# A register load moved ahead of a unit's second products, in a two-layer mixture-of-experts kernel

## The chip, the cores and the metric

The kernel runs on one core of a Trainium2 chip. The metric is the device time of one execution, in microseconds (us).

## What is computed

Two layers follow each other on x of shape (8, 128, 24, 24). Each adds a convolution block on the channel-normalized x and then, for the 4608 tokens of 128 channels, a mixture of eight experts of which each token uses the best two. The part that the change touches is the second half of each layer:

```python
def _L0_ffn_ref(x, gate_w, gate_b, w1, b1, w2, b2):
    ...
    raw_weights = jax.nn.softmax(gate_logits, axis=-1)
    top_w, top_idx = jax.lax.top_k(raw_weights, TOP_K)
    one_hot = jax.nn.one_hot(top_idx, E, dtype=flat_x.dtype)
    gate_output = (one_hot * top_w[..., None]).sum(axis=-2)
    h = jax.nn.gelu(jnp.einsum('td,edh->teh', flat_x, w1) + b1, approximate=False)
    expert_out = jnp.einsum('teh,ehd->ted', h, w2) + b2
    combined = jnp.einsum('ted,te->td', expert_out, gate_output)
```

(T = 4608 tokens, D = 128, H = 512 hidden, E = 8; `_L1_ffn_ref` is the same with other weights.)

## The kernel before

The tokens are sorted by the pair of experts that they use and cut into 36 tiles of 128. A **unit** is one tile with one expert; a layer has `UNITS` = 99 of them, at run time in an order that a table says. `tab_ex`, a row in on-chip memory, has for each unit the column of the expert's weights and the column of the tile's tokens. Engines read it into registers, four units (eight values) at a time, with `table_values` (line 292, one TENSOR_LOAD); TensorE does so in `units(u)`, VectorE reads a table of its own (`tab_ga`) in the same way.

For each unit TensorE makes:

- in `hidden(u)` the **first products**: twelve matmuls of 128x128 (lines 1522 to 1524: high and low halves of weights and tokens in 16 bits) that fill one bank with the 128x512 hidden values. Ahead of them stand register operations that work out addresses from the loaded values (lines 1513 and 1516) and waits for `xt_copied` and `gelu_ready` (line 1519 is one of them).
- in `output(u)` the **second products**: thirteen matmuls (line 1537 the bias, 1541, 1542 and 1545), with two register operations ahead (lines 1531 and 1533) and three waits: `acc_done`, `hhi_ready` ahead of the first of line 1541 and `hlo_ready` ahead of the first of line 1545.
- in `turn(i)`, once for two units, two transposes (line 1505) of a tile that a gather has brought in, with its own waits (line 1503 is one).

Between the two, ScalarE makes the gelu (line 706) and its high half (713), and VectorE the low half (`low`, line 1196); VectorE then adds the unit's result to the accumulator (`add_y`, line 1205). It also copies the transposed tile (1190, 1191). The first products run three units ahead of the second ones. Behind the loop TensorE's further work waits for `acc_done` of the last unit. All orders are written out by hand; each engine goes through its instructions in the order of the code. A TensorE instruction is first issued by the engine's sequencer, which also carries out the register operations and the TENSOR_LOAD, and is executed later; the difference is the sequencer's lead.

The loop over the units is this, and in the kernel before a load for units u+3 to u+6 stands directly ahead of the first products that use it:

Of the kernel before, what the change touches and what calls it, by code (L numbers as in the profile page):

```python
# [55 lines left out]
UNITS = TOPK * NT + NCLS - 1  # L56
# [8 lines left out]
def metaformer_kernel(nc, t, out):  # L65
# [5 lines left out]
    with ExitStack() as ctx:  # L71
# [217 lines left out]
        def table_values(engine, table, u, most, most_first):  # L289

            n = min(4, NU - u)
            _, values = nc.values_load_multi_w_load_instructions(
                table[0:1, 2 * u:2 * (u + n)], engines=[engine], min_val=0, max_val=most,
                skip_runtime_bounds_check_because="the table's entries are clamped to this range")
            first = [nc.s_assert_within(x, 0, most_first, skip_runtime_bounds_check_because=
                                        "the table's entries are clamped to this range") for x in values[0::2]]
            return first, values[1::2]
# [24 lines left out]
        def tile_of(u):  # L322

            return min(u // TOPK, NT - 1)
# [1007 lines left out]
        def _(pe):  # L1332
# [165 lines left out]
            def experts(l):  # L1498

                def turn(i):  # L1500
                    pe.wait_ge(gathered[i % LAND], 16 * (l * (NT // LAND) + i // LAND + 1))
                    if i >= 2:
                        pe.wait_ge(xt_copied[l], i - 1)
                    for k in range(2):
                        ins = tr(bank_xt[i % 2][:].bitcast(F16)[:, k * P:(k + 1) * P],
                                 land[:, i % LAND, k * C // 2:(k + 1) * C // 2].bitcast(F16), ident16[:])
                    ins.then_inc(xt_ready[l], 1)

                def hidden(u):
                    xhi, xlo = xt[:, bass.ds(x_of[u], P)], xt[:, bass.ds(x_of[u] + P, P)]  # L1510
                    hi = [w[:, bass.ds(e_of[u], P)] for w in w1hi[l]]
                    lo = [w[:, bass.ds(e_of[u], P)] for w in w1lo[l]]
                    pe.lower_ap(xhi)
                    pe.lower_ap(xlo)
                    for w in hi + lo:
                        pe.lower_ap(w, for_matmul_weights=True)
                    pe.wait_ge(xt_copied[l], tile_of(u) + 1)
                    if u >= 4:
                        pe.wait_ge(gelu_ready[l], u - 3)
                    for c in range(FC):  # L1520
                        hv = bank_h[u % 4][:, c * P:(c + 1) * P]
                        mm(hv, hi[c], xhi, start=True, stop=False)  # L1522
                        mm(hv, hi[c], xlo, start=False, stop=False)  # L1523
                        ins = mm(hv, lo[c], xhi, start=False, stop=True)  # L1524
                    ins.then_inc(h_ready[l], 1)

                def output(u):
                    bias = pick3x[:, bass.ds(e_of[u], P)]
                    hi = [w[:, bass.ds(e_of[u], C)] for w in w2hi[l]]
                    lo = [w[:, bass.ds(e_of[u], C)] for w in w2lo[l]]  # L1530
                    pe.lower_ap(bias, for_matmul_weights=True)
                    for w in hi + lo:
                        pe.lower_ap(w)
                    if u >= 2:
                        pe.wait_ge(acc_done[l], u - 1)
                    yv = bank_y[u % 2][:, 0:C]
                    mm(yv, bias, b2s[:, l], start=True, stop=False)  # L1537
                    pe.wait_ge(hhi_ready[l], u + 1)
                    for c in range(FC):
                        h = ring_hhi[:, u % 3, c * P:(c + 1) * P]  # L1540
                        mm(yv, h, hi[c], start=False, stop=False)  # L1541
                        mm(yv, h, lo[c], start=False, stop=False)  # L1542
                    pe.wait_ge(hlo_ready[l], u + 1)
                    for c in range(FC):
                        ins = mm(yv, ring_hlo[:, u % 3, c * P:(c + 1) * P], hi[c], start=False, stop=(c == FC - 1))  # L1545
                    ins.then_inc(y_ready[l], 1)

                e_of, x_of = {}, {}

                def units(u):  # L1550
                    for k, (e, x) in enumerate(zip(*table_values(ENG.PE, tab_ex, u, (NT - 1) * 2 * P, (E - 1) * P))):
                        e_of[u + k], x_of[u + k] = e, x

                turn(0)
                pe.wait_ge(table_ready, 4 * (l + 1))
                pe.wait_ge(pick_ready, 4)
                pe.wait_ge(bias_ready, 3)
                pe.wait_ge(w2_ready[l], (FC, W2_PIECES)[l])
                units(0)
                hidden(0)  # L1560
                hidden(1)
                turn(1)
                hidden(2)
                turn(2)
                for u in range(UNITS):
                    if u % 2 == 0 and u // 2 + 3 < NT:
                        turn(u // 2 + 3)
                    if u + 3 < UNITS:
                        if (u + 3) % 4 == 0:
                            units(u + 3)  # L1570
                        hidden(u + 3)
                    output(u)

            def norm_tokens():
# [65 lines left out]
            invert(0)  # L1640
            pe.wait_ge(w1lo_ready[0], E)
            experts(0)
            pe.wait_ge(acc_done[0], UNITS)
            prepare_1()
# [7 lines left out]
            rank_tokens(1)  # L1652
            invert(1)
            experts(1)
            for u in range(NGRP):
                pe.wait_ge(sum_ready[1], u // GPB + 1)
# [34 lines left out]
```

## Time and profile before

| | us |
|---|---|
| median of 3 runs | 603.74 (603.67 to 604.54) |
| span of the profiled execution, first to last instruction | 601.8 |
| TensorE matmuls busy | 473.5 (79%) |
| TensorE weight loads busy | 415.6 (69%) |
| VectorE busy | 443.5 (74%) |
| ScalarE busy | 381.6 (63%) |
| GpSimd busy | 198.1 (33%) |

The profiled execution is known by its span; its own time, with what lies ahead of the first instruction and behind the last, is not listed apart. The median of the runs is 1.9 us above that span. In the profile PE is a matmul, PEld a weight load (each matmul has one), PEldq an instruction of TensorE's sequencer, DVE VectorE, ACT ScalarE, POOL GpSimd. Matmuls are pipelined: one is shown with some 0.22 us though the next one starts 0.056 us behind it, so a hole in the stream is read from starts, or from the idle time of the weight loads. The expert stages run from 138 to 293 us and from 430 to 581 us of the span.

### The profile page before, as it was taken

To read this page: it belongs to the slowest core of one execution; us is meant where nothing else is said; L and a number is where in the kernel's file an instruction comes from. 1 tells how busy PE (TensorE), PEld (TensorE's weight loads), DVE (VectorE), ACT (ScalarE), POOL (GpSimd) and SP (SyncE) were. 2 spreads that over 40 slices of the span, in tenths; PEclk is the share of its full clock that TensorE was granted. 3 is DMA by queue.
4 is the path that set the end of the run, shared out by engine and by line. 5 is a ranking of instruction groups with operands and counts; after the bars stand their busy time and mean duration, and the time that the engine had idled before them with its cause. 6 is when DMAs were issued, how large, how long until landed. Compare 5 with 4: busy or idle time off the path is not lost.

```text
span 601.8 us, 16646 instructions
## 1 busy us (share of the span) xinstructions
PE 473.5 (79%) x6007; PEld 415.6 (69%) x6007; DVE 443.5 (74%) x1179; ACT 381.6 (63%) x708; POOL 198.1 (33%) x296
## 2 busy tenths in 40 slices
PE   4997993357999999998955696710599999999964
PEld 2576670126999999998634476600499999999963
DVE  3799758994777777777579479699577777776743
ACT  1354777714787878775557566494177777777743
POOL 9200000017445784433310000000554387744330
PEclk9998996557999999998976597955599999999987
DMA  9953231231111110040220000013211111100019
GB/s 177 257 192 81 63 101 40 83 88 43 27 25 35 49 48 29 26 168 19 87 90 1 1 1 0 2 42 109 49 31 25 26 44 47 45 24 24 29 31 306
DMA packets 37665, 38.61 MB, mean 64 GB/s; under 512 B 5350, under 2 KB 28084, under 8 KB 37588
## 3 DMA queue, kind: packets, MB, share of 16 engines
q1 hardware_dynamic: 31796, 27.69, 16.1%
q0 software_dynamic: 5056, 9.76, 5.9%
q8 instruction: 52, 0.85, 0.6%
q10 hardware_dynamic: 736, 0.11, 0.2%
q14 instruction: 25, 0.20, 0.1%
HBM read 23.09 MB, written 12.09 MB: 58 GB/s over the span
## 4 chain that ended last, share of the span: by engine, by line
PE 64%; DVE 24%; ACT 5%; issue 3%; DMA 2%; SPq 0%; POOL 0%; DVEq 0%; POOLq 0%; ACTq 0%
PE bank L1522 9%; PE bank L1523 7%; PE bank L1524 7%; PE bank L1545 7%; PE bank L1541 7%; PE bank L1542 7%; PE bank L1602 3%; PE bank L1445 3%; PE bank L1537 2%; PE bank L1476 2%; DVE slab_b L1120 2%; DVE rows L1043 2%; DVE slab_c L970 2%; PE bank L1402 1%; DVE sums L988 1%
## 5 line engine op out<-in xcount | busy, mean ns | idle before, releaser
L706 ACT ACTIVATE slab_c<-bank 128x512 f32<-128x512 f32 x198 | 118.2, 597 | 100.0 <-PE bank L1524 96.0
L502 POOL DMA_INDIRECT land<-routed,inv x72 | 76.9, 1068 | 285.5 <-DVE inv L1137 231.4
L1522 PE MATMUL bank<-slab_b,w1hi 128*128 x792 | 146.5, 222 | 8.2 <-DVE slab_b L1191 5.5
L1524 PE MATMUL bank<-slab_b,w1lo 128*128 x792 | 146.6, 223 | 0.0
L1523 PE MATMUL bank<-slab_b,w1hi 128*128 x792 | 146.6, 223 | 0.0
L1196 DVE SCALAR_TENSOR_TENSOR slab_c<-slab_c 128x512 f16<-128x512 f32 x198 | 136.0, 687 | 5.4 <-issue 5.1
L713 ACT ACTIVATE slab_c<-slab_c 128x512 f16<-128x512 f32 x198 | 122.8, 621 | 0.0
L1205 DVE SCALAR_TENSOR_TENSOR slab_a<-bank,gates,slab_a 128x128 f32 x198 | 69.2, 349 | 61.7 <-PE bank L1545 60.8
L508 POOL DMA_INDIRECT expert_out<-slab_a,inv x72 | 85.0, 1180 | 87.7 <-DVE slab_a L1205 86.1
L1541 PE MATMUL bank<-w2hi,slab_c 128*128 x792 | 110.4, 220 | 0.0
L1542 PE MATMUL bank<-w2lo,slab_c 128*128 x792 | 110.3, 220 | 0.0
L1522 PEld LDWEIGHTS bank<-slab_b,w1hi 128*128 x792 | 78.7, 99 | 15.6 <-DVE slab_b L1191 7.4
L1524 PEld LDWEIGHTS bank<-slab_b,w1lo 128*128 x792 | 78.9, 100 | 0.0
L1545 PE MATMUL bank<-w2hi,slab_c 128*128 x792 | 76.9, 220 | 2.5 <-DVE slab_c L1196 2.5
L1523 PEld LDWEIGHTS bank<-slab_b,w1hi 128*128 x792 | 78.8, 99 | 0.0
L1541 PEld LDWEIGHTS bank<-w2hi,slab_c 128*128 128x128 f16 x792 | 77.9, 98 | 0.0
L1542 PEld LDWEIGHTS bank<-w2lo,slab_c 128*128 128x128 f16 x792 | 77.8, 98 | 0.0
L1545 PEld LDWEIGHTS bank<-w2hi,slab_c 128*128 128x128 f16 x792 | 52.6, 98 | 3.2 <-DVE slab_c L1196 3.1
L1537 PE MATMUL bank<-b2s,pick3x 128*128 128x128 bf16 x198 | 43.6, 220 | 0.0
L643 ACT ACTIVATE orelu<-slab_t,shift,rstd 128x128 f32<-128x128 f32 x72 | 28.5, 479 | 9.0 <-DVE rows L1043 6.9
L1445 PE MATMUL bank<-turned,slab_a 128*128 128x136 f32 x144 | 25.9, 298 | 7.6 <-ACT slab_c L771 5.9
L1445 PEld LDWEIGHTS bank<-turned,slab_a 128*128 128x128 f32 x144 | 21.6, 202 | 9.3 <-DVE slab_a L1290 6.2
(267 smaller groups left out, 785.8 us busy)
## 6 DMA issues: line engine op xcount, KB each, us to landing
routed<-rows SPq DMA_DIRECT2D x8, 612.0 KB, 3.6
slab_c<-expert_out SPq DMA_DIRECT2D x8, 576.0 KB, 5.8
slab_b<-in_x_dram SPq DMA_DIRECT2D x8, 288.0 KB, 7.3
slab_a<-in_x_dram SPq DMA_DIRECT2D x4, 576.0 KB, 8.5
slab_d<-slab_c SPq DMA_DIRECT2D x32, 72.0 KB, 2.0
slab_d<-in_L_ffn_w_dram SPq DMA_DIRECT2D x1, 2048.0 KB, 8.4
out_dram<-slab_a SPq DMA_DIRECT2D x3, 576.0 KB, 2.9
land<-routed,inv POOLq DMA_INDIRECT x72, 2.7
```

Of the source, the lines that this page charges most:

```text
L502: pool.indirect_dma_start(land[:, i % LAND, :], None, routed[l], bass.IndirectOffsetOnAxis(ap=inv[:, i:i + 1], axis=0))\
L508: pool.indirect_dma_start(expert_out[l], bass.IndirectOffsetOnAxis(ap=inv[:, m:m + 1], axis=0), acc[:, m * P:(m + 1) * P], None).then_inc( ...
L706: nc.scalar.activation(ring_h[:, u % 3, :], bank_h[u % 4][:], ACT.Gelu, scale=1.0 / (XS * WS_))\
L713: nc.scalar.activation(ring_hhi[:, u % 3, :], ring_h[:, u % 3, :], ACT.Copy, scale=HS)\
L1196: STT(out=ring_hlo[:, u % 3, :], in0=ring_h[:, u % 3, :], scalar=HS, in1=ring_hhi[:, u % 3, :], op0=ALU.mult, op1=ALU.subtract).then_inc(h ...
L1205: STT(out=at, in0=bank_y[u % 2][:, 0:C], scalar=gates[:, bass.ds(g, 1)], in1=at, op0=ALU.mult, op1=ALU.add).then_inc(acc_done[l], 1)
L1522: mm(hv, hi[c], xhi, start=True, stop=False)
L1523: mm(hv, hi[c], xlo, start=False, stop=False)
L1524: ins = mm(hv, lo[c], xhi, start=False, stop=True)
L1541: mm(yv, h, hi[c], start=False, stop=False)
L1542: mm(yv, h, lo[c], start=False, stop=False)
L1545: ins = mm(yv, ring_hlo[:, u % 3, c * P:(c + 1) * P], hi[c], start=False, stop=(c == FC - 1))
```

## The change

The load for four units is moved from directly ahead of `hidden(u + 3)` to a place one step earlier: behind `hidden(u + 3)` and ahead of `output(u)` in the round before. It loads the same values in the same number of loads.

```diff
@@ -1566,9 +1566,9 @@
                     if u % 2 == 0 and u // 2 + 3 < NT:
                         turn(u // 2 + 3)
                     if u + 3 < UNITS:
-                        if (u + 3) % 4 == 0:
-                            units(u + 3)
                         hidden(u + 3)
+                        if (u + 4) % 4 == 0 and u + 4 < UNITS:
+                            units(u + 4)
                     output(u)
```

On TensorE, at the first of these loads of layer 0, there stands before (L1545 ends the second products of unit 0, L1522 begins the first products of unit 4; ISA is a register operation):

```order
L1545 MATMUL bank<-w2hi_2,slab_c 128x128
L1545 MATMUL bank<-w2hi_3,slab_c 128x128
L292 TENSOR_LOAD tab_ex
L1513 ISA
L1516 ISA x2
L1522 MATMUL bank<-slab_b,w1hi_0 128x128 [waits gelu_ready0,xt_copied0]
```

The load is directly ahead of the register operations that use what it brings.

On TensorE, in the changed kernel, there stands at the load's new place (L1524 ends the first products of unit 3, L1537 begins the second products of unit 0):

```order
L1523 MATMUL bank<-slab_b,w1hi_3 128x128
L1524 MATMUL bank<-slab_b,w1lo_3 128x128
L292 TENSOR_LOAD tab_ex
L1531 ISA
L1533 ISA
L1537 MATMUL bank<-b2s,pick3x 128x128 [waits acc_done0]
L1541 MATMUL bank<-w2hi_0,slab_c 128x128 [waits hhi_ready0]
```

And at the load's old place there stands now:

```order
L1545 MATMUL bank<-w2hi_2,slab_c 128x128
L1545 MATMUL bank<-w2hi_3,slab_c 128x128
L1513 ISA
L1516 ISA x2
L1522 MATMUL bank<-slab_b,w1hi_0 128x128 [waits gelu_ready0,xt_copied0]
```

The load has moved over thirteen matmuls and two register operations; nothing else moves, on this engine or on another. It happens 24 times in each layer; the load for units 0 to 3, ahead of the loop, stays.

## Rows read from the trace of the kernel before

**Rows 1.** The page: TensorE's matmuls, and the granted clock in 40 slices.
```profile
PE 473.5 (79%) x6007; PEld 415.6 (69%) x6007; DVE 443.5 (74%) x1179; ACT 381.6 (63%) x708; POOL 198.1 (33%) x296
...
PEclk9998996557999999998976597955599999999987
```

**Rows 2.** Busy time by stretch of the expert stages, with granted clock and DMA.
```profile
core 0: us, PE busy (x) PEld busy (x) DVE busy (x) ACT busy (x) POOL busy (x), PEclk, DMA share, GB/s
143.30:270.00 126.70, 125.20 (x2190) 122.39 (x2188) 95.78 (x254) 99.76 (x187) 69.72 (x85) 1.00 0.17 50
270.00:279.70 9.70, 7.66 (x104) 7.22 (x101) 7.77 (x21) 4.70 (x9) 2.47 (x2) 0.82 0.07 22
...
436.50:580.00 143.50, 142.40 (x2486) 139.15 (x2484) 103.58 (x262) 108.26 (x195) 78.12 (x92) 1.00 0.12 32
```

**Rows 3.** Line 292 in 150:272 and in 443:577: ns min/median/max, first and last start.
```profile
L292 PEldq TENSOR_LOAD <-tab_ex x21: 587/588/602, 150.6 to 269.4; - x21
...
L292 PEldq TENSOR_LOAD <-tab_ex x23: 587/590/593, 443.3 to 573.4; - x23
```

**Rows 4.** Timeline of TensorE about one load: start, us, what (x4: first of four).
```profile
210.73 0.22 PE L1524 MATMUL bank<-slab_b,w1lo 128*128 x1
...
211.29 0.39 PE L1545 MATMUL bank<-w2hi,slab_c 128*128 x4
211.66 0.22 PE L1522 MATMUL bank<-slab_b,w1hi 128*128 x1
```

**Rows 5.** TensorE's sequencer about the same load, line by line: ns, start.
```profile
L1531 PEldq FUSED_REGOPS  x1: 74/74/74, 209.8 to 209.8; - x1
...
L292 PEldq TENSOR_LOAD <-tab_ex x1: 593/593/593, 210.5 to 210.5; - x1
...
L1513 PEldq FUSED_REGOPS  x1: 74/74/74, 211.2 to 211.2; - x1
...
L1531 PEldq FUSED_REGOPS  x1: 74/74/74, 211.7 to 211.7; - x1
...
L1533 PEldq FUSED_REGOPS  x1: 51/51/51, 211.9 to 211.9; - x1
```

**Rows 6.** Groups: weight loads of line 1522 in 148:272, 281:290, 443:577; last the idle.
```profile
L1522 PEld LDWEIGHTS bank<-slab_b,w1hi 128*128 x333 | 32.5, 98 | 3.6 <-issue 2.3
...
L1522 PEld LDWEIGHTS bank<-slab_b,w1hi 128*128 x24 | 2.3, 98 | 0.1
...
L1522 PEld LDWEIGHTS bank<-slab_b,w1hi 128*128 x363 | 35.4, 98 | 3.7 <-issue 2.0
```

**Rows 7.** Timeline of TensorE about the load before that one.
```profile
205.28 0.39 PE L1545 MATMUL bank<-w2hi,slab_c 128*128 x4
...
205.68 0.10 PEld L1522 LDWEIGHTS bank<-slab_b,w1hi 128*128 x1 [0.19 <-issue]
205.71 0.22 PE L1522 MATMUL bank<-slab_b,w1hi 128*128 x1
```

**Rows 8.** Timeline of TensorE at the first moved load of each layer.
```profile
144.68 0.39 PE L1545 MATMUL bank<-w2hi,slab_c 128*128 x4
145.76 0.22 PE L1522 MATMUL bank<-slab_b,w1hi 128*128 x1 [0.69 <-ACT slab_c L706]
...
437.66 0.39 PE L1545 MATMUL bank<-w2hi,slab_c 128*128 x4
438.46 0.22 PE L1522 MATMUL bank<-slab_b,w1hi 128*128 x1 [0.41 <-issue]
```

**Rows 9.** Timeline of VectorE behind its own load, and TensorE's use of the result.
```profile
199.04 0.17 DVE L1190 COPY gates<-land 128x8 f32<-128x8 f32 x1 [0.31 <-issue]
...
199.32 0.68 DVE L1196 SCALAR_TENSOR_TENSOR slab_c<-slab_c 128x512 f16<-128x512 f32 x1
...
200.87 0.39 PE L1545 MATMUL bank<-w2hi,slab_c 128*128 x4
...
201.42 0.35 DVE L1205 SCALAR_TENSOR_TENSOR slab_a<-bank,gates,slab_a 128x128 f32 x1 [0.55 <-PE bank L1545]
```

## The prediction

> **What bounds the kernel now.** I read the page first, then the expert stages as stretches, then single loads in the timelines.
>
> On the page TensorE's matmuls are the busiest engine, and the granted clock is high in the two blocks of slices that are the expert stages [rows 1]. By stretch, matmuls are busy 125.2 of 126.7 us in the clean part of layer 0 and 142.4 of 143.5 us in that of layer 1, at a granted clock of 1.00, which is the 2.4 GHz level; VectorE is busy 95.8 and 103.6 us, ScalarE 99.8 and 108.3 [rows 2]. There TensorE sets the pace, and what it loses is on the path to the end: the work behind a layer's experts waits for the last unit (`acc_done` at 99). Between 270 and 279.7 us VectorE does another piece of work, TensorE is short of it, and the clock falls to a mean of 0.82 after the pause; this stretch is limited by VectorE.
>
> A shown matmul time hides small holes, so the holes are read from starts. Four L1545 matmuls take 0.39 us with 0.22 for the last: they follow each other by 0.056 us, as the ten from 210.73 to 211.29 do [rows 4]. The last of the four then starts at about 211.46, and the next would be due at 211.51. It starts at 211.66: a hole of 0.15 us. That place is a load. In the one before it the last starts at 205.45, the next at 205.71: a hole of 0.20, and the weight load shows 0.19 of idle put down to "issue", so to no semaphore [rows 7].
>
> The sequencer's rows say why [rows 5]. The TENSOR_LOAD starts at 210.5, when the second products of the unit are already issued: the last of them executes at 211.46, so the sequencer's **lead** is 0.93 us of matmuls, some 17 of them. The load takes 0.593, and the first register operation behind it (L1513) is at 211.2, 0.66 after its start. From there to the first matmul at 211.66 pass another 0.47 us for three register operations and a wait. Load and register operations together are 1.13 us; the lead, with the pitch of the next matmul, covers 0.98. The rest, 0.15, is the hole.
>
> How often: 21 loads in the first window and 23 in the second [rows 3], and one in 281:290. Idle of the L1522 weight loads in these windows is 3.6, 0.1 and 3.7 us [rows 6], 7.4 in all, or 0.164 a load. This idle is short of the hole by some 0.02, since a weight load (0.10) lasts longer than the pitch (0.19 beside 0.20 to 0.21 [rows 7]); with 45 x 0.02 the holes are 8.3 us. The first moved load of each layer costs more, since the lead was short: 145.76 minus 144.85 minus 0.056 is 0.85, and 438.46 minus 437.83 minus 0.056 is 0.57 [rows 8], together 1.4. One more load of the 48 lies in the VectorE-bound stretch and costs nothing. So at most 8.3 + 1.4 = 9.7 us hang on this place.
>
> **The change, step by step.** Removed: the load between second and first products. What stays there is L1513 to the first product, 0.47 us, under a lead that must then exceed about 0.41.
>
> Added: the same load behind the first products, ahead of two register operations, then thirteen products. No DMA moves, and the number of loads stays. The lead at the new place is in the rows: L1531 starts at 209.8, as soon as the first products are issued, and the last of these executes at 210.73 [rows 4, 5]. That is 0.93 again, the same cover of 0.98.
>
> The new work under it: 0.66 for the load to the next instruction, then L1531, L1533 and the issue of the bias product. Before, these always stand under cover, so their cost with an empty queue is bounded. Below: the bare durations, 0.074 + 0.051 = 0.125 [rows 5]. Above: the whole 0.47 that the longer preparation of the first products takes. I take 0.25: L1531 to L1533 is between 0.1 and 0.2 after a load [rows 5], and issue adds about 0.1; it has two of the longer preparation's four instructions. Sum 0.66 + 0.25 = **0.91 against 0.98**: no hole, 0.07 to spare. At the lower bound 0.79; at the upper 1.13, today's hole in a new place and no gain.
>
> Then the lead is nearly gone, so the next step counts. The thirteen second products take 13 x 0.056 = 0.73 us to execute; after a load the sequencer issues twelve first products within 0.1 us or little more (211.66 to L1531 at 211.7 [rows 4, 5]). So when it comes to L1513 it is some 0.6 ahead, and 0.47 fits. Behind that come two more units without a load, in which today's lead also recovers to 0.93 before the next one.
>
> Waits behind the load: the products wait for `acc_done`, `hhi_ready` and `hlo_ready`, now 0.66 later on the sequencer, which makes those of the same unit less urgent. The next unit's come earlier, relative to the data, by the hole that goes. VectorE's low half there starts at 199.32 and lasts 0.68, so it is there at 200.00; the matmuls that use it execute at 200.87 [rows 9], and would at some 200.7. The sequencer may stop there for 0.1 or 0.2 us; 0.7 us of queued matmuls cover it. VectorE itself waits 0.55 us for TensorE in this cycle [rows 9]; it can follow a cycle shorter by 0.2.
>
> Not every load will fit. There are places where the register operations take longer than usual (holes are 0.15 at one load and 0.20 at the next), and the spare is only 0.07. I put 0.05 us on two loads in five (18 of 45), 0.9 us, as an estimate. At the first load of each layer the sequencer still stops for the first low half, and then has 0.47 to do under a shorter lead of some 0.25 (four products): I take 1.2 of the 1.4.
>
> Sum: 8.3 + 1.2 - 0.9 = **8.6 us** off the profiled span of 601.8, which gives 593.2. The median of the runs is 1.9 above the span, and I expect the same distance: 603.74 - 8.6 = **595.1 us**.
>
> A rule that speaks against this change: the Trainium skill, "TensorE: Matmul & The Clock Gate", opening table (engine queue depth), gives TensorE a queue of 64 instructions. With a weight load for each matmul that would be 32 matmuls, a lead of 32 x 0.056 = 1.8 us by its figure, and 1.13 us would never have shown. The trace does not bear it out here: at the load 17 matmuls (34 instructions) are ahead, and the holes are there.
>
> **The rivals.**
>
> (a) The hole moves only in part: the two register operations with an empty queue, or a stall of the instruction stream behind a load, cost 0.35 rather than 0.25, and half of the 8.3 stays, with 0.5 won at the two early loads. For it: the small spare of 0.07. Against: it takes twice the usual time of these operations. 603.74 - 4.2 - 0.5 = 599.0. Chance 0.08.
>
> (b) No change. Either VectorE takes over: its own load keeps it idle 0.31 us per cycle [rows 9], and a shorter cycle would make TensorE wait for the low half; against this is its idle of 0.55 and its busy share of 76% [rows 2]. Or the load is not what makes the hole: another wait that ends at the same time takes the same 0.15 to 0.2 whatever the order, as it would if the queue held 32 matmuls. For this speaks only that the profile says "issue" without naming the load; against it that holes and loads come together, 45 times. 603.7. Chance 0.05 for the first, 0.02 for the second.
>
> The second half of (b) is the case in which the skill's queue depth holds.
>
> (c) Slower: at the new place the lead is short. Directly behind a load it is: L1531 at 211.7, last first product at 211.66 + 11 x 0.056 = 212.28, a lead of 0.56 [rows 4, 5]. If the three units between loads did not restore it, because `hlo_ready` holds the sequencer in the denser cycle, the load would come 0.91 - 0.62 = 0.29 too late against 0.18 today (8.3 / 45): 45 x 0.11 = 5.0 us more, 608.7. It decides where the lead at the load falls under 0.91 - 0.18 - 0.056 = 0.67. Against it: in the rows it is back at 0.93 three units later. Chance 0.04.
>
> That the change doesn't do what it says is excluded by the order of the instructions. That the sequencer goes on while a load is in flight would only make the forecast safer, by up to the 0.9 set aside: 594.2.
>
> **How the numbers follow.** The forecast has 0.81; the time is 595.1. Its own range is 594.0 (all 9.7 gained) to 597 (three times the remainder set aside). To hold 8 in 10 it reaches a little into (a): 593.8 to 598.5. A measurement of this kernel tells some 0.2%, 1.2 us, from no change. Faster by more: 0.81 + 0.08 = 0.89. Within: (b), 0.07. Slower: (c), 0.04.
>
> **What would show it.** In the changed profile: loads still of 0.59 us, 0.7 us earlier in the cycle; L1522's weight loads with idle near 0 in the same windows, instead of 7.4; idle of L1537's weight loads, the new place, under 1 us (rival (a): some 4; (c): over 10); loads some 0.18 us closer together; the granted clock 1.00 in both stages; and the time between the expert stages unchanged. If L1537 or L1545 shows the 7 us, or if VectorE's L1196 is named as what TensorE waits for, the prediction is wrong.

## The result

The changed kernel takes **593.16 us** (median of 5 runs, 592.22 to 594.83) against 603.74 (603.47 to 604.54): a ratio of 0.9832, interval 0.9811 to 0.9852. Two later comparisons of the same kernel gave 594.48 (0.984, 0.9806 to 0.9874) and 594.34 (0.9836, 0.9811 to 0.986). The forecast was 595.1, a ratio of 0.9857, with a range from 593.8: the first median lies 0.6 us under it, the two later ones inside it. The direction was right, and so was the place of the loss; a term of the sum and the range's lower end were wrong.

Busy time of the changed kernel by stretch, clean part of layer 0, the pause, and layer 1 (answers to [rows 2]):

```profile
core 0: us, PE busy (x) PEld busy (x) DVE busy (x) ACT busy (x) POOL busy (x), PEclk, DMA share, GB/s
143.30:267.00 123.70, 123.67 (x2213) 123.44 (x2211) 96.67 (x255) 100.82 (x189) 70.34 (x86) 1.00 0.18 51
267.00:276.00 9.00, 6.84 (x120) 6.52 (x118) 7.90 (x22) 5.03 (x11) 2.95 (x3) 1.00 0.05 17
...
430.20:571.00 140.80, 140.29 (x2505) 139.69 (x2502) 105.17 (x266) 108.49 (x195) 78.81 (x93) 1.00 0.12 33
```

Weight loads are now busy 123.44 of 123.70 us in layer 0's clean part; before it was 122.39 of 126.70. The second line is the surprise: around the pause of TensorE the granted clock is 1.00, which is the upper of its two levels, 2.4 GHz, where before it was 0.82.

The load of the changed kernel in the clean parts, 20 and 23 times, and the groups of weight loads ahead of which a hole (a gap in the stream of matmuls) would stand, in the same windows (148:264 and 436:571; answers to [rows 3, 6]; the last number is the idle time before them):

```profile
L292 PEldq TENSOR_LOAD <-tab_ex x20: 587/591/606, 149.8 to 259.1; - x20
...
L1522 PEld LDWEIGHTS bank<-slab_b,w1hi 128*128 x323 | 31.6, 98 | 0.0
L1537 PEld LDWEIGHTS bank<-b2s,pick3x 128*128 x80 | 7.8, 98 | 0.0
...
L292 PEldq TENSOR_LOAD <-tab_ex x23: 587/589/612, 435.7 to 561.9; - x23
...
L1522 PEld LDWEIGHTS bank<-slab_b,w1hi 128*128 x368 | 36.0, 98 | 0.0
L1537 PEld LDWEIGHTS bank<-b2s,pick3x 128*128 x95 | 9.3, 98 | 0.1
```

The idle time, 7.4 us at 45 loads before, is 0.0 at the old place and 0.1 at the new one for these 43 loads; a load lasts as long as before. One of them in the sequencer's rows (first window 207.75:208.85) and in TensorE's timeline (answers to [rows 4, 5]):

```profile
L292 PEldq TENSOR_LOAD <-tab_ex x1: 592/592/592, 207.8 to 207.8; - x1
L1531 PEldq FUSED_REGOPS  x1: 74/74/74, 208.5 to 208.5; - x1
L1533 PEldq FUSED_REGOPS  x1: 51/51/51, 208.6 to 208.6; - x1
L1513 PEldq FUSED_REGOPS  x1: 74/74/74, 208.8 to 208.8; - x1
```

```profile
208.68 0.22 PE L1524 MATMUL bank<-slab_b,w1lo 128*128 x1
208.74 0.22 PE L1537 MATMUL bank<-b2s,pick3x 128*128 128x128 bf16 x1
...
209.24 0.39 PE L1545 MATMUL bank<-w2hi,slab_c 128*128 x4
209.46 0.22 PE L1522 MATMUL bank<-slab_b,w1hi 128*128 x1
```

When the sequencer goes on behind the load, at 208.5, there are 0.2 us of first products still to come; the bias product follows at the pitch of 0.056, and at 208.8 the sequencer has issued the thirteen second products, 0.6 us ahead of the last of them at 209.41.

**Where the time went**, from starts in the two timelines. Layer 0 from the first L1545 to the first L920 (VectorE's block that causes the pause): 144.68 to 270.97 is 126.29; now 145.16 to 267.09, 121.92. From the first L1545 behind the pause to VectorE's addition of unit 95: 275.11 to 290.33 is 15.22; now 271.22 to 284.67, 13.45. Layer 1 from the first L1545 to the end of the last addition: 437.66 to 582.20 is 144.54; now 431.29 to 571.33, 140.04. That is 4.4 + 1.8 + 4.5, some 10.6 us, and the span (601.8 to 591.1) is 10.7 shorter; elsewhere some differences nearly cancel (layer 0's first L1545 comes 0.5 us later, from unit 95 to layer 1's first L1545 it takes 0.7 less, and behind the last addition 0.2 more). The middle 1.8 us hold one load (0.15); the rest, 1.6, is a faster clock there, which the forecast did not have.

### The profile page after: what moved, and what is told of

It is laid out like the page before. It is cut to its first block, busy times and chain, and to the rows that moved or that the text cites. A ratio compares the mean times of both kernels' runs of the same rounds, so it can differ in the third digit from the quotient of the medians.

```text
span 591.1 us, 16646 instructions
## 1 busy us (share of the span) xinstructions
PE 465.7 (79%) x6007; PEld 412.0 (70%) x6007; DVE 443.7 (75%) x1179; ACT 381.8 (65%) x708; POOL 197.6 (33%) x296
## 4 chain that ended last, share of the span: by engine, by line
PE 63%; DVE 23%; ACT 5%; SPq 3%; issue 2%; DMA 2%; POOL 0%; DVEq 0%; POOLq 0%; ACTq 0%
PE bank L1522 8%; PE bank L1523 8%; PE bank L1524 8%; PE bank L1545 7%; PE bank L1542 7%; PE bank L1541 7%; PE bank L1602 3%; PE bank L1445 2%; PE bank L1476 2%; PE bank L1537 2%; DVE slab_b L1120 2%; DVE rows L1043 2%; DVE slab_c L970 2%; SPq L347 2%; PE bank L1505 1%
## 5 line engine op out<-in xcount | busy, mean ns | idle before, releaser
L1522 PE MATMUL bank<-slab_b,w1hi 128*128 x792 | 145.7, 221 | 5.7 <-DVE slab_b L1191 5.5
L1524 PE MATMUL bank<-slab_b,w1lo 128*128 x792 | 145.7, 221 | 0.0
L1196 DVE SCALAR_TENSOR_TENSOR slab_c<-slab_c 128x512 f16<-128x512 f32 x198 | 136.0, 687 | 5.4 <-issue 5.0
L1522 PEld LDWEIGHTS bank<-slab_b,w1hi 128*128 x792 | 78.5, 99 | 7.2 <-DVE slab_b L1191 6.7
L1545 PE MATMUL bank<-w2hi,slab_c 128*128 x792 | 76.6, 219 | 2.7 <-DVE slab_c L1196 2.7
L1524 PEld LDWEIGHTS bank<-slab_b,w1lo 128*128 x792 | 78.6, 99 | 0.0
L1545 PEld LDWEIGHTS bank<-w2hi,slab_c 128*128 128x128 f16 x792 | 52.3, 98 | 3.4 <-DVE slab_c L1196 3.2
L1537 PE MATMUL bank<-b2s,pick3x 128*128 128x128 bf16 x198 | 43.4, 219 | 0.0
```

Of the source, the lines that this page charges most:

```text
L1196: STT(out=ring_hlo[:, u % 3, :], in0=ring_h[:, u % 3, :], scalar=HS, in1=ring_hhi[:, u % 3, :], op0=ALU.mult, op1=ALU.subtract).then_inc(h ...
```

## The experiments

Where an expectation speaks of theory 1 about the loads, it is the prediction's: a hole is what load and register operations take beyond the lead. The open question after the result was the clock behind the pause, where theory 1 is that the tighter stream keeps it up.

**The same two kernels again** (no edit), for the clock in other executions.

> The kernel before, once more, for a second profile of it. Theory 1 (the pause of TensorE near unit 85 of layer 0, about 2.1 us, tips the granted clock to its lower level for some 3.4 us in the kernel before, and the tighter stream of the changed kernel does not let that happen): 603.7 us, and again a stretch at a granted clock of 0.5 directly behind the pause. Rival (whether the clock falls there is chance, from one execution to the next): 603.7 us within 1 us, and the stretch may be absent.

> The changed kernel, once more. Theory 1: 593 us, no stretch at 0.5 behind the pause. Rival (chance): 592 to 595 us, the stretch may be there, and an execution that has it takes some 1.6 us more than one that has not.

> The changed kernel a third time. If the stretch at the lower clock behind the pause in layer 0 comes by chance, it comes in some looks and not in others, and the median lies between 592 and 595.5 us.

Measured 603.73 us (1.0002, 0.998 to 1.0024), 594.48 and 594.34. The stretch 266:281, with the pause in it, one line each; first the kernel before, in its second execution:

```profile
266.00:281.00 15.00, 12.94 (x198) 12.51 (x196) 10.66 (x29) 8.66 (x16) 4.56 (x4) 0.89 0.06 20
```

The changed kernel, the execution of the section above:

```profile
266.00:281.00 15.00, 12.84 (x228) 12.52 (x226) 12.30 (x31) 9.93 (x18) 4.87 (x4) 1.00 0.07 24
```

The changed kernel, a second execution:

```profile
266.00:281.00 15.00, 12.83 (x199) 12.52 (x197) 10.55 (x26) 8.63 (x17) 4.55 (x5) 0.89 0.06 20
```

The changed kernel, a third:

```profile
266.00:281.00 15.00, 12.84 (x198) 12.52 (x196) 10.76 (x28) 8.79 (x16) 4.81 (x4) 0.89 0.06 19
```

In one of three executions the changed kernel's clock stayed at its upper level, with the same pause (2.2 us from matmul to matmul, 2.1 in the kernel before); in the others it fell as before. Of the four kernels with other loads further down, which keep the pause, three show the fall and one does not. The matmuls tell the price: 228 against 199 in the same 15 us, 29 x 0.056 = 1.6 us. My theory that the tighter stream prevents the fall is refuted, and that the change raised the clock in its first execution is not shown. Chance from one execution to the next fits all of them.

The second execution shows also that the clock behind the pause is not the only thing that differs: with the fall its span is 591.4 us, against 591.1 without it in the first. Ahead of all moved loads, the first product of its layer 0 already comes 2.0 us earlier (137.43 against 139.43); in 120:130 the granted clock is 0.67 there and 0.50 in the first execution.

**Without the pause.** VectorE's nine multiplications are spread over units 66 to 82, in both kernels:

```diff
-            def prepare_1():
+            def spread_weights(k):
                 v.wait_ge(mask_ready, 2)
                 v.wait_ge(setup_act, 2)
-                for k in range(9):
...
+            def prepare_1():
                 v.wait_ge(setup_dve, 3)
...
+                    if l == 0 and 66 <= u < 84 and u % 2 == 0:
+                        spread_weights((u - 66) // 2)
```

> The kernel before, with VectorE's nine multiplications that make TensorE pause in layer 0 (line 920) taken out of their block at unit 84 and put one by one behind every second unit from 66 to 82. This removes the pause (2.1 us) and with it any fall of the clock behind it. Theory 1: 603.7 minus 2.1 minus 1.6 is 600.0 us. Rival (the clock there is chance and counts in few executions): 601 to 602 us.

> The changed kernel with the same spreading. Theory 1: only the pause goes, 593.2 minus 2 is 591 us. Rival (the clock is chance): the same gain as the spreading gives the kernel before. If VectorE's work then makes TensorE wait at other units, the gain is under 1 us in both.

Measured 601.7 us (0.9954, 0.9933 to 0.9976) and **590.82** (0.9779, 0.9745 to 0.9813), the fastest version that computes the reference. The same stretch in the changed kernel with the spreading:

```profile
266.00:281.00 15.00, 15.00 (x273) 15.00 (x271) 11.38 (x25) 12.19 (x22) 5.90 (x6) 1.00 0.09 28
```

No pause, no fall. The gain is 2.0 us on the kernel before, where theory 1 named 3.7 (600.0 us), and 3.7 on the changed one (594.48 to 590.82); these times alone would not have settled the clock. The timelines do: from the first second product of line 1545 (1549 in the kernels with the spreading) to the last addition, layer 0 takes 148.84 and 148.75 us in the two executions of the kernel before and 145.30 with the spreading, 3.5 less. In the changed kernel it takes 144.05 and 144.17 with the fall, 142.69 without it, and 140.37 with the spreading: 3.7 to 3.8 less for pause and fall, 2.3 for the pause alone. So in layer 0 the 3.7 named is there; what the time lacks to 600.0 shows in the profiled execution ahead of the edit, where layer 0's first L1545 comes 1.3 to 1.5 us later (146.15 against 144.68 and 144.86).

**Fewer products between the load and its use.** In the changed kernel the load is moved back into the second products, ahead of the last four or of the last one:

```diff
                         hidden(u + 3)
-                        if (u + 4) % 4 == 0 and u + 4 < UNITS:
-                            units(u + 4)
...
+                    if (u + 4) % 4 == 0 and u + 4 < UNITS:
+                        units(u + 4)
                     pe.wait_ge(hlo_ready[l], u + 1)
```

(for the last one: in the loop behind this wait, at `c == FC - 1`.)

> The load stands among the second products, with only four of the thirteen (line 1545 of the kernel before) behind it. Theory 1 (the hole is what load and register operations together take, 1.13 us, beyond the lead of 0.93 plus a pitch; every product issued between the two adds 0.056 to the lead and costs some 0.01 to issue): four products add 0.18, more than the 0.15 to 0.18 that lacked, so holes of 0.00 to 0.05 at the 45 loads, under 2 us in all, and 594 to 596 us. Rival A (the load must be clear of the second products as a whole, for it blocks them): holes as before, 603 us. Rival B (any place but the one directly ahead of the use does): no hole, as in the changed kernel, 593 to 594.

> The load stands ahead of the last one of the thirteen second products. Theory 1: one product adds 0.046 us, so of the mean hole of 0.18 us some 0.14 stays: 45 x 0.14 is 6 us of holes, about 601 us. Rival A: 603 to 604. Rival B: 593 to 594, no hole. Where the rows show the load and the register operations divided by one product, the price of each is seen by itself.

Measured 594.78 us (0.9837, 0.981 to 0.9863) and 602.74 (0.9979, 0.996 to 0.9998). Weight loads of L1522 in 148:264 and 444:570, first of the kernel before in its second execution:

```profile
L1522 PEld LDWEIGHTS bank<-slab_b,w1hi 128*128 x312 | 30.5, 98 | 3.2 <-issue 2.0
...
L1522 PEld LDWEIGHTS bank<-slab_b,w1hi 128*128 x341 | 33.3, 98 | 3.3 <-issue 1.6
```

With the load ahead of the last second product:

```profile
L1522 PEld LDWEIGHTS bank<-slab_b,w1hi 128*128 x312 | 30.5, 98 | 2.6 <-issue 1.5
...
L1522 PEld LDWEIGHTS bank<-slab_b,w1hi 128*128 x345 | 33.7, 98 | 2.5 <-issue 0.9
```

With it ahead of the last four:

```profile
L1522 PEld LDWEIGHTS bank<-slab_b,w1hi 128*128 x322 | 31.5, 98 | 0.3
...
L1522 PEld LDWEIGHTS bank<-slab_b,w1hi 128*128 x352 | 34.4, 98 | 0.3
```

With one product between, 5.1 / 6.5 = 0.78 of the idle is left, as forecast (0.14 / 0.18 = 0.78); the time is 1.7 us above the 601 that I named, while the profile agrees. With four, 0.6 us are left, and the time is that of the changed kernel within the intervals. So rival A (clear of all second products) and rival B (any other place) fall: what counts is how many products are issued in between. The forecast had 0.046 us for each; from starts, the mean hole of the 41 loads in these windows falls with one product from 0.188 and 0.179 (the two executions of the kernel before) to 0.139, so by 0.04 to 0.05.

**Two half loads.** Two loads of two units each stand in place of one, at the new place and at the old:

```diff
                 def units(u):
-                    for k, (e, x) in enumerate(zip(*table_values(ENG.PE, tab_ex, u, (NT - 1) * 2 * P, (E - 1) * P))):
-                        e_of[u + k], x_of[u + k] = e, x
+                    for j in (u, u + 2):
+                        for k, (e, x) in enumerate(zip(*table_values(ENG.PE, tab_ex, j, (NT - 1) * 2 * P, (E - 1) * P,
+                                                                     at_once=2))):
+                            e_of[j + k], x_of[j + k] = e, x
```

(`table_values` gets the argument `at_once`, in place of its fixed four.)

> At the new place the four units' values come by two loads of two units each, one behind the other, in place of one of four. Theory 1: with d for such a load, 2 x (d + 0.065) + 0.20 must fit under 0.98; if d is as long as for four units (0.59) it takes 1.51, a hole of 0.53 us ahead of the bias product at each of 45 loads, 24 us, about 617 us; if d is half as long (0.30) it takes 0.93 and there is no hole, 593 us. Rival (the sequencer goes on while a load is in flight): no hole whatever d, 593 to 594 us.

> The kernel before, with the load at its old place in two halves. Theory 1: the hole of 0.18 grows by what two loads take more than one: by 0.66 each if d is 0.59, so 0.84 at each load, 45 x 0.66 is 30 us more, about 633 us; if d is 0.30, nothing or 0.07 each, 604 to 607 us. Either way this kernel's loss less that of the kernel with the halves at the new place should be near the cover that the new place has left, (0.13 + 0.18) x 45, about 14 us. Rival: a loss of the same size at both places.

Measured 597.14 us (0.9878, 0.9844 to 0.9913) and 608.75 (1.0077, 1.0047 to 1.0106). A half load takes 0.330. At the new place, the halves, L1531 behind them, and the timeline of TensorE, about one load:

```profile
L292 PEldq TENSOR_LOAD <-tab_ex x2: 329/330/331, 156.4 to 156.8; - x2
L1531 PEldq FUSED_REGOPS  x1: 74/74/74, 157.2 to 157.2; - x1
```

```profile
157.27 0.22 PE L1524 MATMUL bank<-slab_b,w1lo 128*128 x1
157.44 0.23 PE L1537 MATMUL bank<-b2s,pick3x 128*128 128x128 bf16 x1
```

From L1531 at 157.2 to the bias product at 157.44 is the price that the prediction could only bound, with the queue nearly empty: 0.24 (the starts behind these rounded rows are 157.206 and 157.445; 43 of 46 such places give 0.239 or 0.240, three 0.30). The forecast's 0.25 was right. Its sum by theory 1 is 2 x (0.330 + 0.065) + 0.24 = 1.03 against 0.98, a hole of 0.05. Idle ahead of the bias product's weight loads, in 148:264 and 444:570:

```profile
L1537 PEld LDWEIGHTS bank<-b2s,pick3x 128*128 x80 | 7.8, 97 | 1.3
...
L1537 PEld LDWEIGHTS bank<-b2s,pick3x 128*128 x87 | 8.5, 97 | 1.1
```

The hole has come to the new place, 2.4 us of idle, or from starts 0.053 a load. The kernel is 2.7 us slower than the changed one (597.14 to 594.48); the intervals of these two overlap, so it is the rows that decide. The rival, that the sequencer goes on while a load is in flight, falls: L1531, which uses nothing of what is loaded, starts only behind both halves. At the old place theory 1 gives 0.47 + 0.79 - 0.98 = 0.28 a load; the rows there:

```profile
L1522 PEld LDWEIGHTS bank<-slab_b,w1hi 128*128 x304 | 29.7, 98 | 5.8 <-issue 5.8
...
L1522 PEld LDWEIGHTS bank<-slab_b,w1hi 128*128 x333 | 32.5, 98 | 5.9 <-issue 5.9
```

11.7 us for 40 loads, or 0.29. The two places differ by 11.6 us in time (608.75 and 597.14), near the 14 named. The expectation's alternatives were for halves of 0.59 or 0.30; the duration lies near the lower. Both times lie above what was named for 0.30 (593 us, and 604 to 607), as a half takes 0.33 and the operations at the new place 0.24 where 0.20 stood in the sum.

**No load at all** (the columns are constants, so the order of the table is left out and the products are those of other units; the register operations go too):

```diff
                 def hidden(u):
+                    e_of[u], x_of[u] = u % 8 * P, min(u // 2, NT - 1) * 2 * P
...
-                units(0)
...
-                        if (u + 4) % 4 == 0 and u + 4 < UNITS:
-                            units(u + 4)
```

> The changed kernel without any load or register operation of TensorE in the expert stages: the columns of weights and tokens are constants (unit u takes expert u mod 8 and tile u/2), so the products are those of other units than the table's, while their number, shapes and waits stay. Theory 1: in the changed kernel the sequencer's work is wholly covered by its lead, so taking it all away gains nothing but the fill at the start of each layer (some 0.6 us for the first load and up to 0.3 us a unit there) and the last 0.2 us holes: 592 to 594 us. Rival: the load and the register operations still cost the changed kernel time that is not seen as holes (each load 0.1 us or more): under 590 us.

Measured 590.88 us (0.9788, 0.976 to 0.9816), 3.5 under the changed kernel on the same chip, so outside the 592 to 594 of theory 1. The timelines show that it isn't the loads in the loop. Layer 0 from the first L1545 to the first L920 takes 143.98 to 265.62, 121.64; the changed kernel's three executions take 121.92, 121.65 (143.13 to 264.78) and 121.78 (143.82 to 265.59). Layer 1 takes 428.35 to 568.27, 139.92; the changed kernel 140.04, 139.92 and 139.92. In the loops nothing was left to gain. The rest is elsewhere. Around the pause this execution had the clock at its upper level: 13.13 us to the addition of unit 95, against 15.08 in the third execution of the changed kernel, 1.95 less. Between the last addition of layer 0 and the first first product of layer 1 it takes 136.93 us against 137.91, 1.0 less; kernels that keep the loads take 136.91 to 137.94 there, so this is scatter. From there to layer 1's first L1545 it takes 5.37 us (422.98 to 428.35) instead of 6.57 (425.89 to 432.46), 1.2 less, at a mean granted clock of 0.76 against 0.56. Whether the clock rises earlier there because load and register operations are gone was not tested. These three are more than the 3.8 us between the spans (592.2 and 588.4); 0.3 is lost again behind the last addition. The expectation left the clock out again.

## Why the prediction missed, and where it held

- **The place of the loss held.** 9.7 us were said to hang on the holes. From starts they are 8.3 us at the 45 loads and 1.4 at the first moved load of each layer in the kernel before; in the changed kernel 0.1 and 0.3. The kernel without loads is no faster in the loops.
- **The lead held.** 0.98 of cover at the new place against 0.66 for the load and 0.25 (measured 0.24) for the operations behind it: 0.08 us to spare, and four kernels with other distances and loads behave as this sum says.
- **Rivals.** (a) would show some 4 us of idle at L1537; it is 0.1. For the first half of (b), TensorE would wait for VectorE's L1196: it does not in layer 0's clean part, and in layer 1 once, 0.3 us at the layer's end, where the kernel before shows the same wait. For the second half, the hole would not depend on load and order: it does, with one product or four between, and it comes to the new place with two half loads. The Trainium skill ("TensorE: Matmul & The Clock Gate", opening table) gives TensorE a queue of 64 instructions, which with a weight load for each matmul would be 32 matmuls and, as an estimate, a lead of 1.8 us. The trace does not agree: that would have hidden the two half loads, 1.03 us with their register operations, and they leave a hole. (c) needs a lead under 0.67 us at the load; in the changed kernel's profiled execution it is 0.84 or more at every moved load.
- **The step that failed is a term of the sum.** "About 0.9 us" was set aside for loads that do not fit; the rows show 0.1. The longer register operations stayed under the spare. The first loads gave 1.1 where 1.2 was said. With 8.2 + 1.1 = 9.3 in place of 8.6 the forecast would have been 594.4 us, beside 594.3 for the median of all 16 runs of the changed kernel.
- **The range failed with it.** Its lower end took all holes as won and nothing else (594.0, widened to 593.8). It had no term for the scatter of the same kernel from run to run: the 16 runs lie between 592.22 and 595.52 us, six of them under 593.8, and the kernel before ran from 601.25 to 607.19 us in 23 runs, against the 603.67 to 604.54 of the three that the forecast started from. So the first median is low in part by luck.
- **Nor was there a term for the clock.** The sum treated the stretch from 270 to 279.7 us as a constant ("this stretch is limited by VectorE"), though [rows 2] showed its clock at 0.82. The fall there costs 1.6 us, and it was absent in the profiled execution that belongs to the first median. It is one part of the scatter and does not explain the miss by itself: the second execution had the fall and took 593.52 us, which is under the range too. That "the granted clock 1.00 in both stages" came out in that first execution was chance around the pause.

By terms, in the profiled pair: the forecast was 8.3 + 1.2 - 0.9 = 8.6. Measured were 4.4 + 4.5 in the loops and 0.15 at the load behind the pause, some 9.0 (the holes from starts sum to 9.3), and 1.6 from the clock; the small differences in stretches that the change hardly touches sum to some 0.1.

## What to carry to other kernels

A register load on a sequencer costs only what it takes beyond that engine's lead: read the lead from the trace (start of the sequencer's instruction against the execution of the last product issued before it), add what is queued in between, and set load plus register operations against it. To hide one, put some already prepared work between load and use; here four products did nearly as well as thirteen (0.6 us of idle left). And where a stretch of the trace shows a lowered clock, give it a term and a range of its own, take the range from many runs of the same kernel, and profile a second execution before reading a difference there as an effect.

## What was not expected of the hardware

- A load of four values takes 0.330 us and one of eight 0.590: by these two, some 0.065 a value and 0.07 fixed; so two half loads cost 0.07 more than a whole one, and with the 0.065 that pass behind each, 0.13.
- With the queue nearly empty, the time from L1531 to the bias product is 0.239 or 0.240 us at 43 of 46 places; the irregular holes before the change (0.14 at some loads, 0.2 to 0.3 at others) were not traced to a cause. They lie in register operations behind a load, and this stays open.
- After a pause of 2.1 to 2.2 us in the same place, TensorE's clock fell to the lower of its two levels (1.2 of 2.4 GHz) in two of three profiled executions of the changed kernel and in both of the kernel before, and not in the other; what decides was not found.
